# Moving two early DMA sends from ScalarE's queue to SyncE's, and eight score pieces from before the first attention step into it

**Profiler page.** One profiled execution on the slowest core, in us unless ns is written; L12 is line 12 of the kernel. 1 busy time (PEld: TensorE's weight loads), 2 busy tenths in 40 slices (PEclk: granted clock), 3 DMA queues, 4 the chain that ended last, 5 costly groups with the idle time before them and its releaser, 6 DMA issues. The chain is left out here.

```text
span 1153.6 us, 17822 instructions
## 1 busy us (share of the span) xinstructions
PE 1018.9 (88%) x6184; PEld 503.7 (44%) x6184; DVE 866.3 (75%) x1770; ACT 590.1 (51%) x819; POOL 286.7 (25%) x268
## 2 busy tenths in 40 slices
PE   6869999999999999889889779989889768889990
PEld 3433333333333333217778622332323217668880
DVE  4989999988888988405889968878888824755554
ACT  1324555657666666784734226655555543433432
POOL 6743212110115210002300056402020121332222
PEclk9979999999999999998989858999989988999995
DMA  5893140052002000000101034302010001242216
GB/s 190 284 305 62 28 83 2 1 111 87 2 1 69 1 1 1 1 1 32 55 29 39 1 103 125 99 15 66 28 65 23 26 27 47 65 148 70 74 56 223
DMA packets 68889, 76.33 MB, mean 66 GB/s; under 512 B 8828, under 2 KB 62972, under 8 KB 68796
## 3 DMA queue, kind: packets, MB, share of 16 engines
q1 hardware_dynamic: 60108, 60.53, 18.5%
q0 software_dynamic: 3408, 9.34, 2.3%
q10 hardware_dynamic: 5280, 5.25, 1.7%
HBM read 45.37 MB, written 29.15 MB: 65 GB/s over the span
## 5 line engine op out<-in xcount | busy, mean ns | idle before, releaser
L611 DVE TENSOR_REDUCE piece_max<-self_banks 128x1 f32<-128x512 f32 (+3 forms) x640 | 348.8, 603 | 39.6 <-PE self_banks L467 27.0
L558 ACT ACTIVATE early<-self_banks 128x1024 f32<-128x1024 f32 (+3 forms) x320 | 273.7, 895 | 161.3 <-PE self_banks L485 159.6
L1700 DVE TENSOR_REDUCE cross_piece_max<-banks 128x1 f32<-128x512 f32 x256 | 164.0, 683 | 32.5 <-PE banks L1590 31.5
L1672 ACT ACTIVATE cross_probs<-banks 128x1024 f32<-128x1024 f32 x128 | 126.6, 1023 | 100.5 <-PE banks L1613 98.4
L495 PE MATMUL self_banks<-early,V 128*17 128x512 f32 (+3 forms) x1280 | 148.0, 534 | 1.8 <-ACT early L558 1.6
L424 POOL TENSOR_SCALAR_AFFINE_SELECT early<-early 128x512 f32<-128x512 f32 x64 | 40.7, 636 | 349.1 <-ACT early L558 348.8
L1590 PE MATMUL banks<-kx_few,stackx 97*128 97x512 bf16 x256 | 96.7, 419 | 17.9 <-DVE cross_piece_max L1700 9.2
L467 PE MATMUL self_banks<-late 96*128 96x512 bf16 (+3 forms) x256 | 82.3, 342 | 2.5 <-DVE piece_max L611 1.7
L1613 PE MATMUL banks<-stackx,kx_few 99*128 99x512 bf16 x256 | 79.7, 395 | 0.7 <-DMA stackx<-cross_shift 0.6
L1590 PEld LDWEIGHTS banks<-kx_few,stackx 97*128 97x128 bf16 x256 | 25.6, 100 | 109.4 <-DVE cross_piece_max L1700 60.8
L1622 PE MATMUL banks<-cross_probs,vx_few 128*17 128x512 f32 x512 | 70.9, 627 | 0.4 <-ACT cross_probs L1672 0.4
(11 more groups left out here) (325 smaller groups left out, 1839.7 us busy)
## 6 DMA issues: line engine op xcount, KB each, us to landing
stackx<-xparts SPq DMA_DIRECT2D x96, 64.0 KB, 2.3
xin<-sent SPq DMA_DIRECT2D x39, 129.0 KB, 2.1
qparts<-late SPq DMA_DIRECT2D x8, 384.0 KB, 3.3
kparts<-late SPq DMA_DIRECT2D x8, 384.0 KB, 4.7
late<-kparts SPq DMA_DIRECT2D x2, 1536.0 KB, 16.8
xparts<-xparts_sb SPq DMA_DIRECT2D x8, 384.0 KB, 2.7
o_tok<-in_w SPq DMA_DIRECT2D x4, 768.0 KB, 5.0
o_tok<-in_w SPq DMA_DIRECT2D x6, 512.0 KB, 4.7
```

Source lines behind the costliest of these rows:

```text
L558: nc.scalar.activation(probs[:, i % 3, 2 * pair:2 * pair + 2, st["off"]:C], ps[:, 2 * pair:2 * pair + 2, st["off"]:C], ACT.Exp, scale=SCAL ...
L611: nc.vector.tensor_reduce(piece_max[:, u % 2, pc["row"], pc["at"]:pc["at"] + 1], slot[:, 0:pc["w"]], AX.X, ALU.max).then_inc(side_read, 1)
L1672: nc.scalar.activation(probs[:, i % 3, 2 * pair:2 * pair + 2], ps[:, 2 * pair:2 * pair + 2], ACT.Exp, scale=SCALE).then_inc(probs_ready, 1)
L1700: nc.vector.tensor_reduce(piece_max[:, u % 2, pc["row"], pc["at"]:pc["at"] + 1], slot[:, 0:pc["w"]], AX.X, ALU.max).then_inc(side_read, 1)
```

**Old kernel.**

| | before |
|---|---|
| median of 3 runs | 1155.37 us |
| profiled execution | 1155.37 us, span 1153.6 us |
| busy over the span: TensorE, VectorE, ScalarE, GpSimd | 88%, 75%, 51%, 25% |
| 72 to 76 us: TensorE busy, VectorE busy, granted TensorE clock | 2.99, 3.42, 0.50 |
| 76 to 80 us: the same | 3.68, 1.56, 0.73 |
| 90 to 100 us: the same | 9.29, 9.51, 1.00 |
| 140 to 200 us: the same | 58.12, 54.95, 1.00 |
| 200 to 300 us: the same | 98.47, 89.80, 1.00 |
| shift of unit 1 | made at 83.9 to 84.2 us, sent from 84.18 us |
| GB/s over the span's first 14 fortieths | 190 284 305 62 28 83 2 1 111 87 2 1 69 1 |

**Reference program.**

```python
q, k = _apply_rope(q, cos, sin), _apply_rope(k, cos, sin)
scores = jnp.einsum('bhqd,bhkd->bhqk', q, k) / jnp.sqrt(D_K)
scores = jnp.where(causal[None, None], scores, -jnp.inf)
attn = jax.nn.softmax(scores, axis=-1)
out = jnp.einsum('bhqk,bhkd->bhqd', attn, v).transpose(0, 2, 1, 3).reshape(B, T, D)
x = _layernorm(x + jnp.einsum('btd,ed->bte', out, Wo_w) + Wo_b)
x = _layernorm(x + xattn(x, ctx_1024))
x = _layernorm(x + experts(x))
```

**Change tried.** Three things move. The list "before" ends with the turn of unit 0, so that the first eight pieces of unit 1 run inside step 0, where there are 20 side items for 12. The shift of unit 0 is sent by SyncE, ahead of its stores of the last two key units, and no longer by ScalarE. Load 2 is issued by SyncE once it has sent the shift of unit 1, and no longer by ScalarE after the last parts are made. VectorE's last remainders stay behind the turn of unit 0, which is now the end of the list.

```diff
--- before.py
+++ after.py
@@ -233,7 +233,7 @@
                 for i, st in enumerate(steps):
                     first_of.setdefault(st["unit"], i)
                 where = {item: n for n, item in enumerate(order)}
-                before = order[:where[("turn", 0)] + 1 + 2 * EVEN]
+                before = order[:where[("turn", 0)] + 1]
 
                 due, at = [], len(before)
                 side = []
@@ -340,6 +340,8 @@
                     sp.dma_start(tri[:], causal).then_inc(consts_in, 16)
 
                     for n, (t, m, c) in enumerate(units):
+                        if n == len(units) - KD:
+                            send_shift(0)
                         sp.wait_ge(p3_ready, n + 1)
                         for b, (s, many) in enumerate(RUNS):
                             sp.dma_start((qparts, kparts)[t][:, s:s + many, m, c * C:(c + 1) * C],
@@ -351,6 +353,9 @@
 
                     for u in range(1, len(works)):
                         send_shift(u)
+                        if u == 1:
+                            sp.wait_ge(s_parts_out[1], 16 * len(RUNS) * TC)
+                            load(2)
                         if u == NG + 1:
                             sp.wait_ge(s_parts_out[0], 8 * len(RUNS) * len(units))
                             sp.wait_ge(probs_used, first_of[NG])
@@ -528,19 +533,10 @@
                                 if n >= SLOTS:
                                     act.wait_ge(s_parts_out[n // 4 % 2], 16 * len(RUNS) * TC * (n // SLOTS))
                                 nc.scalar.copy(parts[:, n % SLOTS, 0], whole[:, n % 4]).then_inc(p1_ready, 1)
-                        if pair == len(units) // KD:
-                            act.wait_ge(shift_ready, 1)
-                            for b, to in enumerate(works[0]["shift_to"]):
-                                act.dma_start(to, shift[:, 0, b]).then_inc(shift_in[0], 16)
                         if pair:
                             for n in (KD * pair - 2, KD * pair - 1):
                                 act.wait_ge(rest_ready, n + 1)
                                 nc.scalar.copy(parts[:, n % SLOTS, 1], rest[:, n % 4]).then_inc(p2_ready, 1)
-
-                    act.wait_ge(p3_ready, len(units))
-                    act.wait_ge(s_parts_out[1], 16 * len(RUNS) * TC)
-                    for to, there in loads[2]:
-                        act.dma_start(to, there).then_inc(s_load[2], 16)
 
                     def output_copy(i):
                         u = steps[i]["unit"]
@@ -632,8 +628,7 @@
                                                     ALU.mult).then_inc(side_read, 1)
                     for item in before:
                         side_item(item)
-                        if item == ("turn", 0):
-                            remainders(len(units) // KD - 1)
+                    remainders(len(units) // KD - 1)
                     for third in thirds:
                         for item in third[0] + third[1] + third[2]:
                             side_item(item)
```

**Effect.** The kernel now needs 0.92% more time.

The changed kernel takes 1167.07 us (median of 6 runs, 1166.14 to 1168.73) beside 1156.07 us for the kernel before: the ratio is 1.0092, with a 95% interval of 1.0076 to 1.0107. The kernel is slower by 10.6 us (0.0092 x 1156.07), where +6 was forecast. Its profiled execution took 1165.02 us, 2 us less than the median, with a span of 1163.3 us, 9.7 us longer than before; so the traces account for 9.7 us of the 10.6.

A forecast was written before the change was run, and what follows sets the result against it. VectorE and TensorE were taken to run almost without gaps once attention has started. Moved pieces 2.5, later first shift 1.7 and load 2 stall 2 make about +6 us: 1161.2 us, range 1157.0 to 1167.0 us.

The forecast's parts named there:

- the direction: Whole kernel: slower by over 0.2% has a chance of 0.85, within 0.2% 0.1, faster by over 0.2% 0.05.
- the first gap: VectorE's wait for the shift of unit 0: eight pieces, 2.5 us, move after the scores; shift 1 to 3 us later.
- No loss between the shift of unit 1 and the load: From the shift of unit 1, at about 88 us, to the pieces reading load 2: no term in the sum.
- The wait for load 2: Load 2 lands at 106 us, pieces due at about 102.5 us; 2 us of a possible 4 us taken as stall.
- Nothing behind the wait: After the stall for load 2: the sum has no term for any further loss.
- Later work would not take the delay up: TensorE later is busy 98.47 of 100, so time lost at 70 to 105 us should stay lost.

**Why the prediction was wrong: the direction and the first gap held, the load and the clock behind the waits were too small.**

**Main cause.** The change issues load 2, the queries and keys of the second 512 tokens, only after the shift of unit 1 has gone out. (A unit is four heads and 512 queries; its shift is two rows made from the maxima of its scores, which its attention steps need.) That is at 89.7 us instead of 76.2, the load takes 16.7 us, and TensorE's first matmul on it moves from 98.53 to 107.08 us. Moving this load alone in the kernel before made it 6.7 us slower (ratio 1.0058), and issuing it early again in the changed kernel, from the same engine, cut the loss from 10.6 to 5.0 us (ratio 1.0092 to 1.0043). What is left, about 5 us, comes with the other two moves: the eight score pieces, whose maxima VectorE reduces, taken out of the wait for the first shift, and that shift sent from SyncE. With the pieces alone put back the ratio was 1.0058, with that shift alone put back 1.0067. 6.7 us for the late load alone and 5.0 us for the rest make 11.7 us, which the intervals, of about 2 us either way, do not tell from the 10.6 measured.

**The first gap: right.** The prediction said that the eight reductions (2.5 us) would come after the scores instead of into the wait, and that the shift would land 1 to 3 us later, 4.2 us in all, with the shift of unit 1 ready at about 88 us. It was made at 88.01 us, 3.9 us later than before. The first scores started at 78.04 us for 77.01. The first shift was issued 0.4 us later, not 0.9, and took 5.7 us to land for 5.1; so 1.0 us of the 3.9 came from it, for 1.7 in the sum, and 2.8 us arose behind the first scores, for 2.5. Part of those 2.8 may be the clock, which was 0.50 from 78 to 80 us where it had been 0.95; the two do not come apart in this trace.

**No loss between the shift of unit 1 and the load: wrong.** The sum had no term there. The changed kernel lost 1.6 us more between the shift of unit 1 and the maxima of unit 3, the last unit that does without load 2 (5.43 less 3.85), in a stretch from about 88 to 92 us in which the granted clock was 0.58 and 0.57 and VectorE was busy for only 0.13 of 2 us at 90. The kernel before had 1.00 there. But this loss hardly lengthened the kernel, as load 2 landed when it did: with the pieces put back these maxima began 2.1 us earlier, at 102.30 us, and VectorE waited 4.58 us in place of 2.95, so that its first piece with the load came only 0.4 us earlier.

**The wait for load 2: the term that was sized wrong, and the step that failed.** The prediction worked out that the load would land at 106 us and the pieces be due at 102.5 us, a stall of about 4 us, and then took only 2 of it, as less traffic might make the load faster than 16.8 us. Without traffic it took 16.7 us, so the landing came at 107.0 us and nothing was left to halve; beside the stores, in the kernel before, it had taken 19.0 us. VectorE's wait was 2.95 us, on top of pieces that were due 5.4 us late. The first piece with load 2 started 8.5 us late, while the terms of the prediction make 2.5 + 1.7 + 2 = 6.2, and with the whole stall they would have made 8.2.

**Nothing behind the wait: wrong.** After the wait for the load the clock was 0.70 and 0.50 from 108 to 112 us, and the delay grew from 8.5 to 9.5 us. With only the load moved, after a wait of 4.1 us, the clock was 0.50 from 104 to 110 us and 1.8 us more were lost. With 12 matmuls of zeros put into the wait for the load the clock stayed at 1.00 behind it, and from the first piece with load 2 to the start of a batch of 14 pieces VectorE took 5.79 us for 6.81; the kernel's time did not show the gain (ratio 1.0105, for 1.0092 without the zeros). By the Trainium skill, TensorE: Matmul & The Clock Gate, What's actually happening, the clock follows how busy TensorE has been, and "activity releases the throttle"; the filled wait agrees with it. The stall for load 2 was worth its own length and another 1.0 to 1.8 us.

**Later work would not take the delay up: right.** The delay was 9.5 us at 129 us, it was still 9.5 us at 520 us (a load of constants is issued at 529.04 us for 519.50), and the spans differ by 9.7. In between it did move, to 7.0 us at about 800 us (793.15 and 800.12). In the trace with load 2 moved early again the delay was 5.7 us at the shift of unit 4, 6.2 at 520 us and 7.8 at the end. So an us or two at the end of a trace may come from elsewhere.

The whole forecast was +6 us; the profile's ledger is 3.9 + 1.6 + 3.0 + 1.0 = 9.5 us. Not settled is how the 5 us beside the load divide between the pieces and the sender of the first shift: put back singly they gave 3.9 and 2.9 us, with intervals of about 2 us either way, and the profiled executions differ by up to 5 us in when the last parts are made. What the sender costs hangs on that. With load 2 given back to ScalarE the first shift was made early, at 66.65 us, and stood behind SyncE's stores until 74.03 us; with the shift given back to ScalarE it was made at 67.36 us and left at 67.40. In the one trace of the changed kernel it was made at 71.81 us and left at 72.32, and how often that kernel makes its shift early no trace shows.

What sets off the half clock at 88 us is open as well. Such a stretch, some 10 us behind the first scores, came in three of the five traces in which the eight pieces are reduced behind the first scores, each after a wait for the first shift of over 5 us, and in none of the three in which they are reduced in that wait. But it was absent after a wait of 6.0 us in the kernel with load 2 early, so the length of that wait does not explain it.

**What to carry to other kernels.**

When a load moves behind another event, work out its landing from its issue and the duration that the trace has for a load of that size, compare it with its first use, and keep the whole difference; that there will be less traffic is no reason to halve it unless a row shows the gain. Do not hang a long load on a chain of small transfers and compute that it does not need: here the first shift, of 4 KB, took 5 to 6 us to land beside the stores, the second was made 10 us after that, and only then did the load of 16.7 us start. Look behind each wait of TensorE of several us for a stretch at half clock, and count it. Independent work is better put into such a wait than behind it: with the eight pieces back in the first wait the kernel lost 6.7 us in place of 10.6.

**What the runs showed of the hardware.**

- A DMA of 4 KB took from issue to landing 1.6 us at best in the kernel before, 5 to 6 us with the DMA engines at a share of 1.09, mostly by stores, and 9.7 us with stores beside it and two loads of 1536 KB issued ahead of it; a queue of its own did not spare it (6.0 us from ScalarE, in the kernel with the shift put back, and 5.7 us from SyncE).
- The stores of the parts ran at some 380 GB/s, and load 2 without them at about 210 GB/s at a share of 1.15; the load took 16.7 us alone and 19.0 us with stores beside it, from the issue of its second half to its landing.
- In the changed kernel the clock fell only after TensorE had gone back to work: after a wait of 3.06 us matmuls began again at 107.08 us, and the granted clock was 1.00 from 106 to 108, 0.70 from 108 to 110 and 0.50 from 110 to 112 us. After the longer waits for this load, of 3.60, 4.13 and 4.48 us (first shift put back, load alone late, pieces put back), it was already at 0.50 when matmuls began.
- The traces show two rhythms ahead of the change: in two of the eight the first shift was made at about 67 us and in six at about 72 us. With the first shift sent by ScalarE again, a start earlier by 4.4 us was 3.1 us at the shift of unit 4.
